# Hub columns taken from h, norms by a power on GpSimd, and fp32 operands for some products of a two-layer graph kernel

### What does this kernel compute?

```python
h = relu(layernorm(x, axis=-1))                  # each row of 1024
fv = h.mean(axis=features)                       # one value per node
# every node is tied to the top nodes by fv (9, of which the first is dropped: 8 hubs)
A = max(A0, A0.T); A[diag] = 1                   # A0[i, hubs] = 1
gc = lambda y, W, b: (A / A.sum(2)) @ (y @ W.T + b)
out = x + gc(relu(gc(h.T, adj, b1)), adj, b2).T
```

### What was edited?

- Hub columns are gathered from `h_f32` on GpSimd for all samples and multiplied by the weights on TensorE in two groups of two samples (`hubs`), with the row sum of h as ninth column; VectorE forms the bias, the hub rows and the excess for two samples at a time.
- GpSimd computes the reciprocal deviation with the operation `pow`; the square root on ScalarE and the Newton step on VectorE go away.
- The weights are transposed twice: unscaled in fp32 (`w_raw`) and scaled for the fp16 halves (`w_t`), the low half by VectorE straight from PSUM.
- Operands are fp32 for layer 1 of sample 0 and for the second product of sample 0; everything else has fp16 halves.
- Splits, set-asides and the addition of b2 are dealt out anew among the engines, and the orders of all engines are rewritten; x of tile (0, 0) is loaded ahead of the weights.

```diff
+    H_F32 = ((0, 0), (0, 1))
+    G_F32 = (0,)
+    GROUPS = ((0, 1), (2, 3))
+        PE_ORDER = (('bias',), ('warm', 9), ('raw',), ('weights',),
+                    ('bound_row',), ('gemm1_k0', 0, 0), ('gemm1_k0', 0, 1), ('colsum', 0),
+                    ('gemm1_k1', 0, 0), ('colsum', 1), ('gemm1_k1', 0, 1), ('colsum', 2),
+                    ('bound_all',), ('gemm1_k0', 1, 0), ('colsum', 3), ('gemm1_k1', 1, 0),
+                    ('gemm1', 1, 1), ('gemm1', 2, 0), ('gemm1_k0', 2, 1), ('hubs', 0),
+                    ('gemm1_k1', 2, 1), ('gemm1', 3, 0), ('gemm1_k0', 3, 1), ('hubs', 1),
+                    ('gemm1_k1', 3, 1), ('gemm2', 0, 0), ('flag',), ('gemm2', 0, 1),
+                    ('gemm2', 1, 0), ('gemm2', 1, 1), ('gemm2', 2, 0), ('gemm2', 2, 1),
+                    ('gemm2', 3, 0), ('gemm2', 3, 1))
         def gather(eng, columns, n):
-            for m in range(KT):
-                eng.wait_ge(s_aside[n][m], 1)
+            for k in range(KT):
+                eng.wait_ge(s_h[n][k], 1)
             for t, v in enumerate(columns):
-                ins = eng.tensor_copy(hub_p[:, n, :, t:t + 1], g_f32[:, n, :, bass.ds(v, 1)])
+                ins = eng.tensor_copy(hub_h[:, :, n, t:t + 1], h_f32[:, n, :, bass.ds(v, 1)])
# GpSimd
+            def norm(n, k):
+                pool.wait_ge(s_var[n][k], 1)
+                v = nrm[:, n, 0, k:k + 1]
+                link(pool.tensor_scalar(v, meanvar[:, n, k, 1:2], EPS, HS ** -2, ALU.add, ALU.mult))
+                link(pool.tensor_tensor(rstd[:, n, k:k + 1], v, power[:, :], ALU.pow))
+                pool.tensor_scalar(nmr[:, n, k:k + 1], meanvar[:, n, k, 0:1], rstd[:, n, k:k + 1], -1.0,
+                                   ALU.mult, ALU.mult).then_inc(s_norm[n][k], 1)
-            def hub_excess(n):
...
+                link(pool.tensor_tensor(u_sum[:, n], g_sum[:, n], d_sum[:, n], ALU.add))
+                link(pool.tensor_scalar(u2[:, n], u_sum[:, n], DEG / N, 1.0, ALU.mult, ALU.mult))
# VectorE
+            def bias1(z):
+                ns = samples(z)
+                dve.wait_ge(s_scales, 1)
+                dve.wait_ge(s_hub[z], 1)
+                c.link(V.tensor_reduce(hub_sum[:, :, ns], ps_hub[:, :, ns, 0:T], AX.X, ALU.add))
+                for m in range(KT):
+                    V.tensor_scalar(bq[:, m, ns], hub_sum[:, m, ns], sc_raw[:, 0:1], b1p[:, m:m + 1],
+                                    ALU.mult, ALU.add).then_inc(s_bias1[z], 1)
+            def hub_rows(z):
...
+            def hub_excess(z):
...
+            def set_aside(n, m):
+                dve.wait_ge(s_gemm1, GEMM1_ORDER.index((n, m)) + 1)
+                V.tensor_copy(g_f32[:, n, m], unit("gemm1", n, m)[:, :, :].rearrange("p a n -> p (a n)")
+                              ).then_inc(s_aside[n][m], 1)
# VectorE's order behind the statistics
+            h_low(1, 0)
             bound_largest()
             bound_power()
             bound_inverse()
+            weights_low()
+            h_low(1, 1)
+            h_low(2, 0)
+            bound_copy()
+            rank_quarters()
+            rank_values()
+            rank_places()
+            set_aside(1, 0)
+            set_aside(1, 1)
+            doubts()
+            h_low(3, 0)
+            h_low(3, 1)
             bias1(0)
...
# TensorE
+            def hubs(z):
+                first, last = GROUPS[z][0], GROUPS[z][-1] + 1
...
+                for m in range(KT):
+                    for k in range(KT):
+                        ins = MM(ps_hub[:, m, first:last].rearrange("p n t -> p (n t)"),
+                                 w_raw[:, k, m * P:(m + 1) * P],
+                                 hub_h[:, k, first:last].rearrange("p n t -> p (n t)"),
                                  start=k == 0, stop=k == KT - 1)
# second product
+                if n in G_F32:
+                    terms = [(w_raw[:, k], g_f32[:, n, k]) for k in range(KT)]
+                else:
+                    pe.wait_ge(w_ready, 1)
+                    terms = [(w_t[:, w, k], g_split[:, n, l, k]) for k in range(KT) for w, l in TERMS]
```

More of the change, by code:

```diff
@@ L40, in adjacency_gnn_kernel @@
     RING = 3
+    H_F32 = ((0, 0), (0, 1))
+    G_F32 = (0,)
+    RAW = (0,)
+    ASIDE = (0, 1, 2, 3)
+    GROUPS = ((0, 1), (2, 3))
+    GROUP_OF = {n: z for z, group in enumerate(GROUPS) for n in group}
     TILES = tuple((n, k) for n in range(B) for k in range(KT))
@@ L95, in adjacency_gnn_kernel @@
         sc2 = sb("sc2", [P, KT])
+        sc_raw = sb("sc_raw", [P, 3])
         stats = sb("stats", [P, B, KT, NH, 6])
@@ L101, in adjacency_gnn_kernel @@
         nrm = sb("nrm", [P, B, 4, KT])
+        power = sb("power", [P, 1])
         rstd = sb("rstd", [P, B, KT])
@@ L121, in adjacency_gnn_kernel @@
         flag_int = sb("flag_int", [P, 1], I32)
[L124 to L130, removed]
+        hub_h = sb("hub_h", [P, KT, B, T + 1])
+        hub_sum = sb("hub_sum", [P, KT, B])
+        bq = sb("bq", [P, KT, B])
+        hub_g = sb("hub_g", [P, KT, B, T + 1])
+        excess = sb("excess", [P, KT, B])
+        d_sum = sb("d_sum", [P, B, KT])
+        u_sum = sb("u_sum", [P, B, KT])
         u2 = sb("u2", [P, B, KT])
@@ L146, in adjacency_gnn_kernel @@
         in_small = sem("in_small")
+        s_raw_t = sem("raw_weights_transposed")
+        s_raw = sem("raw_weights_ready")
         s_bound = sem("layer1_bound_ready")
@@ L159, in adjacency_gnn_kernel @@
         w_ready = sem("w_ready")
-        x_in = [[[sem(f"x_in{n}_{k}")] for k in range(KT)] for n in range(B)]
+        x_in = sem_per_tile("x_in")
         s_fvset = sem("ranking_buffers_set")
@@ L181, in adjacency_gnn_kernel @@
         s_hubs = [sem(f"hub_products_gathered{n}") for n in range(B)]
[L182 to L185, removed]
+        s_hub = [sem(f"hubs_through_layer1_{z}") for z in range(len(GROUPS))]
+        s_bias1 = [sem(f"bias1_ready{z}") for z in range(len(GROUPS))]
+        s_q8 = [sem(f"q8_ready{z}") for z in range(len(GROUPS))]
+        s_excess = [sem(f"hub_excess_ready{z}") for z in range(len(GROUPS))]
         s_gemm1 = sem("gemm1_done")
@@ L243, in when_flagged @@
                     body(n)
-        PE_ORDER = (("bias",), ("warm", 9), ("weights",), ("bound_row",), ("warm", 4),
[3 rows of a table removed]
-                    ("gemm1_k0", 1, 1, 0), ("gemm1_k1", 1, 1, 0), ("colsum", 2), ("colsum", 3), ("sums",),
[3 rows of a table removed]
[L256 to L259, removed]
+        PE_ORDER = (('bias',), ('warm', 9), ('raw',), ('weights',),
[8 rows of a table added]
+        WHOLE = [(step[0].split("_")[0],) + step[1:] for step in PE_ORDER
+                 if step[0] in ("gemm1_k0", "gemm1", "gemm2")]
+        UNITS = [step + (z % RING,) for z, step in enumerate(WHOLE)]
         UNIT_OF = {step[:3]: step[3] for step in UNITS}
-        GEMM1_ORDER = [step[1:3] for step in PE_ORDER if step[0] == "gemm1_k1"]
-        GEMM2_ORDER = [step[1:3] for step in PE_ORDER if step[0] == "gemm2"]
+        GEMM1_ORDER = [step[1:3] for step in UNITS if step[0] == "gemm1"]
+        GEMM2_ORDER = [step[1:3] for step in UNITS if step[0] == "gemm2"]
         def unit(kind, n, m):
@@ L317, in _ @@
         def _(sp):
[L318 to L324, removed]
+            sp.dma_start(x_sb[:, 0, 0], x[0, 0:P, :]).then_inc(x_in[0][0], 16)
             sp.dma_start(adj_sb[:, :, :], adj.rearrange("(m p) s -> p m s", p=P)).then_inc(in_adj, 16)
-            for n in range(B):
-                load(n)
+            for n, k in TILES[1:]:
+                sp.dma_start(x_sb[:, n, k], x[n, k * P:(k + 1) * P, :]).then_inc(x_in[n][k], 16)
             stores = 0
@@ L359, in _ @@
             pool.memset(eps_t[:, :], EPS * HS ** -2).then_inc(consts, 1)
+            pool.memset(power[:, :], -0.5).then_inc(s_cleared, 1)
             pool.memset(ones[:, :], 1.0).then_inc(consts, 1)
@@ L417, in h_low @@
                                    ALU.subtract).then_inc(s_hlo[n][k], 1)
-            def hub_excess(n):
[L421 to L431, removed]
             def hub_values(n):
+                pool.wait_ge(s_excess[GROUP_OF[n]], 1)
                 for m in range(KT):
                     pool.wait_ge(s_g[n][m], 1)
[L437 to L441, removed]
+                link(pool.tensor_tensor(u_sum[:, n], g_sum[:, n], d_sum[:, n], ALU.add))
+                link(pool.tensor_scalar(u2[:, n], u_sum[:, n], DEG / N, 1.0, ALU.mult, ALU.mult))
+                if n not in G_F32:
+                    link(pool.tensor_copy(u_split[:, n, 0, :, 0], u2[:, n]))
+                    link(pool.tensor_tensor(u_split[:, n, 1, :, 0], u2[:, n], u_split[:, n, 0, :, 0], ALU.subtract))
             def set_hubs(n, columns):
@@ L457, in add_bias2 @@
                                    ).then_inc(s_xb[n][m], 1)
+            hubs = {}
+            norm(0, 0)
             bound()
-            w_split()
-            scales()
[L462 to L471, removed]
+            norm(0, 1)
+            norm(1, 0)
+            norm(1, 1)
+            h_high(1, 0)
```

(236 more changed lines are left out.)

152 lines of the change are left out of this document (71 added, 81 removed), and 6 rows, old and new, of the table PE_ORDER.

### What did one profiled run look like?

The page is one execution under the profiler, slowest core; times in us unless marked ns, Lnnn a source line. Parts: engine busy times, 40 slices in busy tenths (PEclk is TensorE's granted clock), DMA queues, the critical chain, the costliest instruction groups (busy, mean ns, idle before and its releaser), DMA issues.

```text
span 87.5 us, 1182 instructions; the slowest of 8 cores (85.2 to 87.5 us)
## 1 busy us (share of the span) xinstructions
PE 65.5 (75%) x290; PEld 31.5 (36%) x290; DVE 54.6 (62%) x157; ACT 47.0 (54%) x71; POOL 46.3 (53%) x139
## 2 busy tenths in 40 slices
PE   0396499999999999599509999409992199969800
PEld 0395493453434346244103344103340133324500
DVE  5656489969998008679889219802939078946610
ACT  2300752767779906990599999930999910000000
POOL 4030035049199900099888869877792788830000
PEclk9999999999999999999996699997599956999999
DMA  0969899700000000000000000050051405345560
GB/s 24 323 159 262 281 373 347 259 15 0 0 0 7 0 0 0 0 0 0 4 4 0 0 0 0 0 240 0 7 240 56 187 4 240 163 165 201 190 239 20
DMA packets 3026, 8.77 MB, mean 100 GB/s; under 512 B 324, under 2 KB 840, under 8 KB 3016
## 3 DMA queue, kind: packets, MB, share of 16 engines
q1 hardware_dynamic: 3008, 8.65, 29.5%
q10 hardware_dynamic: 8, 0.00, 0.0%
HBM read 4.46 MB, written 4.19 MB: 99 GB/s over the span
## 4 chain that ended last, share of the span: by engine, by line
PE 32%; POOL 30%; DVE 12%; issue 8%; DMA 7%; POOLq 2%; DVEq 2%; ACT 1%; SPq 1%; ACTq 0%
PE ps_ring L1034 18%; DMA x_sb<-x 7%; PE ps_ring L1058 6%; POOL gt L428 5%; PE ps_cs L1002 4%; POOL g_split L449 4%; POOL gt L423 3%; DVE hub_p L311 3%; POOL x_sb L456 3%; POOL gt L426 2%; POOL u L437 2%; POOL hub_p L311 2%; POOL d_sum L431 2%; PE ps_ring L1096 2%; POOL u_split L441 2%
## 5 line engine op out<-in xcount | busy, mean ns | idle before, releaser
L1058 PE MATMUL ps_ring<-g_split,w_t 128*128 128x512 f16 (+1 forms) x102 | 24.7, 406 | 7.6 <-POOL g_split L449 7.6
L1058 PEld LDWEIGHTS ps_ring<-g_split,w_t 128*128 128x128 f16 x102 | 10.5, 105 | 21.6 <-issue 13.5
L1034 PE MATMUL ps_ring<-h_f,w_t 128*128 128x512 f32 x32 | 16.1, 651 | 0.0
L824 DVE SCALAR_TENSOR_TENSOR h_f<-ps_ring,sc,x_sb 128x512 f32<-128x512 f32 (+1 forms) x17 | 11.6, 714 | 7.1 <-POOL x_sb L456 4.1
L1034 PE MATMUL ps_ring<-h_split,w_t 128*128 128x512 f16 x48 | 12.6, 421 | 4.1 <-ACT g_f L548 4.1
L563 ACT ACTIVATE g_f<-g_f,bq,sc 128x1024 f32<-128x1024 f32 x8 | 9.9, 1235 | 6.8 <-DVE bq L798 6.8
L416 POOL TENSOR_TENSOR h_split<-h_f,h_split 128x1024 f16<-128x1024 f32 x4 | 8.5, 2134 | 6.6 <-ACT h_split L536 6.5
L713 DVE BATCH_NORM_STATS2 stats<-x_sb 128x6 f32<-128x512 f32 x16 | 10.8, 679 | 1.5 <-DMA x_sb<-x 1.5
L530 ACT ACTIVATE h_f<-x_sb,nmr,rstd 128x1024 f32<-128x1024 f32 x8 | 9.9, 1236 | 0.8 <-DVE nmr L746 0.5
L815 DVE SCALAR_TENSOR_TENSOR g_split<-g_f,q,g_split 128x1024 f16<-128x1024 f32 x8 | 10.2, 1280 | 0.2
L1034 PEld LDWEIGHTS ps_ring<-h_f,w_t 128*128 128x128 f32 x32 | 6.4, 212 | 7.4 <-issue 7.4
(11 more groups left out here) (94 smaller groups left out, 73.3 us busy)
## 6 DMA issues: line engine op xcount, KB each, us to landing
x_sb<-x SPq DMA_DIRECT2D x8, 512.0 KB, 10.4
out<-h_f SPq DMA_DIRECT2D x6, 512.0 KB, 2.7
out<-h_f SPq DMA_DIRECT2D x3, 256.0 KB, 2.7
adj_sb<-adj SPq DMA_DIRECT2D x1, 256.0 KB, 2.8
out<-h_f SPq DMA_DIRECT2D x2, 128.0 KB, 3.1
bias_rows<-b ACTq DMA_DIRECT2D x2, 1.0 KB
```

Of the source, the lines that this page charges most:

```text
L824: V.scalar_tensor_tensor(result[:, n, m, cols], place(n, m, cols), sc2[:, m:m + 1], x_sb[:, n, m, cols], ALU.mult, ALU.add).then_inc(s_o[n ...
L1034: ins = MM(unit("gemm1", n, m)[:, hf], w[:, m * P:(m + 1) * P], src[:, hf * HALF:(hf + 1) * HALF], start=k == 0 and z == 0, stop=k == KT - ...
L1058: ins = MM(place(n, m, cols), w[:, m * P:(m + 1) * P], src[:, cols], start=z == 0, stop=z == len(terms) - 1)
```

### What were the times without the change?

| What | Value |
|---|---|
| time, median of three runs | 89.28 us |
| span of the profiled execution, slowest core | 87.5 us (all cores: 85.2 to 87.5) |
| TensorE busy | 65.5 us, 75% |
| VectorE, ScalarE, GpSimd busy | 54.6, 47.0, 46.3 us |
| chain that ended last, by engine | TensorE 32%, GpSimd 30%, VectorE 12%, DMA 7% |

### What was predicted before the run?

TensorE waiting for others, mostly GpSimd's hub columns, bounds the kernel. From 89.3 us: earlier second product -6.4, waits -4.6, fp32 sample +2.7, clock -3.4 give 77.6; predicted 77 us, range 71.5 to 82.5.

### What happened to the run time?

Change in run time: -10.7%.

The changed kernel takes 80.5 us, median of four runs (79.43 to 81.69), against 89.1 us of the kernel before in the same comparison. The ratio to the kernel before is 0.893, 95% interval 0.888 to 0.898; it rests on 79.43 and 79.66 us, because in some executions one die, or both, runs at a lower clock and takes longer, and ratios and the times of the experiments leave these out (four of the six experiments then have one or two executions and no interval, and of a profile taken in one of them only what all its cores show is read). The profiled execution of the changed kernel took 79.43 us; its slowest core spans 77.6 us (all cores 74.4 to 77.6).

A forecast was written before the change was run, and what follows sets the result against it.

The forecast's parts named there:

- That waits between the samples of the second product, ended by GpSimd, bound the kernel: TensorE, from the rank of the hubs on: 10.8 us of waits in all, the last three ended by GpSimd's hub columns.
- The links of the chain: GpSimd's serial chain of tiny operations per sample on the hub columns: some 0.33 us each.
- That about 3 us of waits stay: Behind the second product's start: of 7.6 us of gaps about 3 stay, as VectorE interleaves low halves and outputs; -4.6 us.
- That the second product starts 6.4 us earlier: Start of the second product: near 44 us instead of 50.4, the saving in layer 1 included; -6.4 us.
- the last h tile: End of the last h tile: near 26 us instead of 30.5, with VectorE free for splits and set-asides.
- That norms on GpSimd bring h earlier: Norms move to GpSimd, freeing VectorE for splits and set-asides; the last h tile comes near 26 us instead of 30.5.
- That the full clock comes back with the waits, 3.4 us: TensorE: the lower clock, 24 records in 7.03 us instead of 5.34, goes in two samples of three; -3.4 us.
- That fp32 costs sample 0 2.7 us: Second product of sample 0 on TensorE: eight products cost 2.7 us more in fp32 than as fp16 halves.
- That a power of some 4 us could turn it to the other side: GpSimd's eight serial powers at some 4 us: last h tile about 49 us, kernel about 95; slower by over 1% 0.06.

### Why the time fell, and where the prediction missed

The prediction was 77 us, 71.5 to 82.5, faster; 80.5 us was measured. That the number came so near is partly luck: against the profiled execution of 79.43 us, the start of the second product was put 5.5 us too early, and the waits (2.2 us), the fp32 sample (0.8) and the end of the kernel (0.5) each came out better than was forecast. Step by step:

- **That waits between the samples of the second product, ended by GpSimd, bound the kernel: right, and it is the main cause of the gain.** The second product shrank from 32.4 to 23.9 us on the slowest cores, and that is 8.5 of the 9.9 us by which the span fell: about 6.8 us of waits and 3.4 us of lower clock gone, 1.9 us of longer fp32 sample added. With the sum over hub columns put back on GpSimd, a serial chain per sample, and all else as changed, a wait of 5.2 to 5.4 us came back and the kernel took 86.9 us. The links of the chain, put at some 0.33 us each from one row, took 0.41 us on the mean of its eight operations in the kernel before.
- **That about 3 us of waits stay: mis-sized.** 0.78 us stayed. VectorE's interleaving of low halves and outputs was feared as the next limit, and it was one in the kernel before: with the chain left out there, GpSimd stood 3.95 us for a low half ahead of sample 2, and the kernel took 85.3 us. In the changed kernel the 0.78 us that stayed is in the same place: ahead of sample 2, behind VectorE's low half (to 60.1 us) and GpSimd's copies (to 62.8). Its new order of VectorE was not undone alone, so that the order made the wait shorter is argued, not shown; that sample 0 needs no low halves was not the reason, as with fp16 halves for it too no such wait came back (at most 1.2 us). That kernel took 83.7 us, since TensorE had to wait 3.08 us ahead of the second product.
- **That the second product starts 6.4 us earlier: this is the step that failed.** It started 0.9 us earlier on the slowest cores, 2.4 in the median of the eight. The ingredient was right: the last h tile ended at 25.4 us (26 was said), and the column sums for the ranking at 28.3 instead of 32.9. But from there to the second product the new kernel needs 21.2 us, the old one 17.5. GpSimd gathers the hub columns of both samples of a group before TensorE may go on; TensorE stood 2.68 us for them in the middle of layer 1, and on four of the eight cores, the slowest among them, the 24 records behind took 7.03 us at a granted clock of 0.75 instead of 5.34 at 1.00. With the hub product put behind work that was ready anyway, the second product started at 47.1 us and the kernel took 78.2 us. That accounts for 2.4 of the 5.5 us missed on the slowest core; the other 3.1 us no run takes apart. The prediction had left out a new wait, in the order of an engine that the new design itself placed there.
- **That norms on GpSimd bring h earlier: right, and worth 4.0 us.** With the norms back on ScalarE and VectorE, and the weights' low half in time, the kernel took 84.2 and 84.9 us; the second product was as short but began at 54.4 us. The gain was needed to pay for the longer way from the ranking to the second product. The losses of the parts undone (6.5 us for the chain, 4.0 for the norms, 3.3 for the fp32 sample) add up to 13.8 us, more than the whole gain of some 9.5 that the ratio gives; that fits a design with costs of its own, but no run shows that the parts add.
- **That the full clock comes back with the waits, 3.4 us: right.** Two samples went from 7.03 us at a granted clock of 0.76 to 5.34 at 1.00. **That fp32 costs sample 0 2.7 us: somewhat less,** 1.9. The 0.50 us per record was the mean of a group whose first eight took 4.84 us; later ones took 0.45 each.
- **That a power of some 4 us could turn it to the other side: it did not.** It took 0.55 us, and the three links of a norm 1.2 us where nothing disturbed them.

### What carries over to other kernels?

When tiny serial operations per sample stand between two products, doing them for two samples at once, off data that exists earlier, can be worth more than a saving on the busy engine: busy time of TensorE fell by only 4 us here, the span by 10. But place the new consumer in an engine's order where its data is ready: a product that waits for a gather holds all the ready work behind it, and here, on half the cores, that work then ran at a lower clock. To undo a part for a test, keep the rest of its engine's order in time, or the test measures two things (87.1 against 84.6 us here).

### What did the runs show of the hardware that was not expected?

One gather copy of GpSimd, two elements per partition, took 2.69 us where the others took 0.18 to 0.20. It began at 34.8 us, and it ended as VectorE's two low halves did. The copies of the whole kernel (minimum, median, maximum ns), those that began between 34.7 and 34.8 us, and VectorE's timeline:

```profile
L307 POOL COPY hub_h<-h_f x32: 182/186/2687, 34.2 to 40.5; 128x2 f32 x32
```

```profile
L307 POOL COPY hub_h<-h_f x2: 186/1436/2687, 34.7 to 34.8; 128x2 f32 x2
```

```profile
35.14 2.34 DVE L713 TENSOR_TENSOR h_split<-h_f,h_split 128x1024 f16<-128x1024 f32 x2
```

Those two operations of VectorE (35.14 to 37.48 us) each read two operands from SBUF. The Trainium skill, "SBUF — State Buffer", section "SBUF: two separate sides", says that VectorE with two SBUF inputs and a reading GpSimd share one port pair by an "exclusive lock", held for the whole instruction. The trace agrees in that the copy stood until both were done; its record begins 0.3 us before the first of them, and why it did not go ahead is not shown. That this standing is the larger part of TensorE's 2.68 us is read from the trace; a kernel with those low halves elsewhere was not run. With the sum over hub columns put back on GpSimd, its small links show the same: a maximum of 0.27 us and three additions of 0.76 us together took 1.30 and 1.61 us for sample 1, between 51.4 and 54.4 us, while VectorE ran two operations with two SBUF inputs from 51.33 to 53.80.

The same stand of 2.68 us was followed by a full clock on one core (24 records in 5.34 us at 1.00, core 0) and by a lower one on another (7.03 us at 0.75, core 7), in one execution. Of the spread between these two cores, 74.4 and 77.6 us, 1.7 us lies there; another 1.6 us lies in the first eight records of layer 1, 3.67 us at 1.00 on core 0 and 5.32 at 0.69 on core 7.
